# Attention in batches of four node groups, in one list over both layers, with eight probability buffers

### What does this kernel compute?

```python
for b in range(BLOCKS):                      # 2 layers
    q = split_heads(x @ wq[b].T)
    k = split_heads(x @ wk[b].T)
    v = split_heads(x @ wv[b].T)
    score = jnp.tanh(jnp.einsum('hnd,hmd->hnm', q, k))
    att = jnp.einsum('hnm,hmd->hnd', score, v)
    att = att.transpose(1, 0, 2).reshape(N, H)
    x = x + jax.nn.relu(att @ ffn_w[b].T + ffn_b[b])
fenzi = x @ x.T
...
cos_sim = jax.nn.softmax(fenzi / (fl @ fl.T), axis=-1)
top_v, top_i = jax.lax.top_k(cos_sim, TOPK)
...
```

### Which lines change?

A batch has four groups, six batches make a tile, and there are eight buffers of probabilities in place of six; the three score slots stay. TensorE goes through one list of all 72 batches of both layers: ahead of weighing a batch it scores the next one, also where that belongs to the next tile or layer. The small jobs get new places among the six batches, and ScalarE takes up its share of them after other groups.

```diff
-PROBS = 2 * SLOTS
-BATCHES = BLOCKS // SLOTS
+BATCH = 4
+PROBS = 2 * BATCH
+BATCHES = BLOCKS // BATCH
...
-                        if g == 5:
+                        if g == 7:
                             relu_of(b, t - 1, f)
-                        if b == 0 and g == 11:
+                        if b == 0 and g == 15:
                             k_hi_of(1, t - 1, f + 1)
-                        if b == 1 and g == 17:
+                        if b == 1 and g == 19:
                             unit_hi_of(t - 1, f + 2)
-                        if g == 20 and not isinstance(t, int):
+                        if g == 19 and not isinstance(t, int):
                             q_hi_of(t + 1, f + 3)
...
-                    pe.wait_ge(side_done, f)
-                    score_batch(t, 0)
-                    for k in range(BATCHES):
-                        if k == 1:
-                            feed(b, t - 1, f)
-                        if k + 1 < BATCHES:
-                            score_batch(t, k + 1)
-                        if k == 0:
-                            pe.wait_ge(att_kept, CREDIT + TILES * b + t)
-                        if k == 2 and b == 0:
-                            keys(1, f + 1)
-                        if k == 2 and b == 1:
-                            y_to_rows(f + 1)
-                        if k == 3 and b == 0:
-                            values(1, f + 2)
-                        if k == 4 and b == 1:
-                            unit_to_columns(t - 1, f + 2)
-                        if k == 5 and t < TILES - 1:
-                            queries(b, t + 1, f + 3)
...
-                        weigh_batch(t, k)
+            def score_batch(b, t, k):
+                for g in range(k * BATCH, (k + 1) * BATCH):
+                    score(b, t, g)
...
+            def jobs_before_scores(b, t, k):
...
+                else:
+                    f = job_f(b, t - 1)
+                    if k == 1:
+                        feed(b, t - 1, f)
+                    if k == 4 and t < TILES - 1:
+                        queries(b, t + 1, f + 3)
+                    if k == 4 and t == TILES - 1 and b == 0:
+                        queries(1, 0, first_q[1])
+
+            def jobs_before_weighing(b, t, k):
...
+                else:
+                    f = job_f(b, t - 1)
+                    if b == 0 and k == 2:
+                        keys(1, f + 1)
+                    if b == 1 and k == 2:
+                        y_to_rows(f + 1)
+                    if b == 0 and k == 3:
                         values(1, f + 2)
...
+                    if b == 1 and k == 3:
+                        unit_to_columns(t - 1, f + 2)
+
+            batches = [(b, t, k) for b in range(LAYERS) for t in range(TILES) for k in range(BATCHES)]
+            queries(0, 0, 0)
+            pe.wait_ge(side_done, first_q[0] + 1)
+            score_batch(0, 0, 0)
+            for i, (b, t, k) in enumerate(batches):
+                jobs_before_scores(b, t, k)
+                if i + 1 < len(batches):
+                    b1, t1, k1 = batches[i + 1]
+                    if k1 == 0:
+                        pe.wait_ge(side_done, job_f(b1, t1 - 1) if t1 else first_q[b1] + 1)
+                    score_batch(b1, t1, k1)
+                if k == 0:
+                    pe.wait_ge(att_kept, CREDIT + TILES * b + t)
+                jobs_before_weighing(b, t, k)
+                weigh_batch(b, t, k)
```

More of the change, by code:

```diff
@@ L525, in first @@
                     f = last_tile[b]
-                    if b == 0 and g == 5:
+                    if b == 0 and g == 7:
                         last_gate_of(f)
-                    if b == 0 and g == 14:
+                    if b == 0 and g == 15:
                         k_hi_of(0, TILES - 1, f + 3)
-                    if b == 1 and g == 5:
+                    if b == 1 and g == 7:
                         relu_of(0, TILES - 1, f)
-                    if b == 1 and g == 11:
+                    if b == 1 and g == 15:
                         k_hi_of(1, TILES - 1, f + 1)
-                    if g == 20:
+                    if g == 19:
                         q_hi_of(1, second_q[b])
@@ L542, in later @@
                     def later(g):
-                        if g == 5:
+                        if g == 7:
                             relu_of(b, t - 1, f)
-                        if b == 0 and g == 11:
+                        if b == 0 and g == 15:
                             k_hi_of(1, t - 1, f + 1)
-                        if b == 1 and g == 17:
+                        if b == 1 and g == 19:
                             unit_hi_of(t - 1, f + 2)
-                        if g == 20 and not isinstance(t, int):
+                        if g == 19 and not isinstance(t, int):
                             q_hi_of(t + 1, f + 3)
-                        if g == 20 and isinstance(t, int) and b == 0:
+                        if g == 19 and isinstance(t, int) and b == 0:
                             q_hi_of(0, first_q[1])
@@ L859, in _ @@
             pe.wait_ge(y0_cols, CREDIT + TILES - 1)
[L860 to L873, removed]
-                for k in range(BATCHES):
-                    if b == 0:
-                        if k == 1:
[L877 to L882, removed]
-                    if k == 4 and b == 1:
-                        values(1, f + 2)
-                    if k == 5:
-                        pe.wait_ge(side_done, second_q[b])
-                    if k + 1 < BATCHES:
-                        score_batch(0, k + 1)
-                    if k == 0:
[L890 to L899, removed]
-                            keys(1, f + 1)
[L901 to L906, removed]
-                    pe.wait_ge(side_done, f)
-                    score_batch(t, 0)
-                    for k in range(BATCHES):
-                        if k == 1:
-                            feed(b, t - 1, f)
-                        if k + 1 < BATCHES:
-                            score_batch(t, k + 1)
-                        if k == 0:
-                            pe.wait_ge(att_kept, CREDIT + TILES * b + t)
-                        if k == 2 and b == 0:
-                            keys(1, f + 1)
-                        if k == 2 and b == 1:
-                            y_to_rows(f + 1)
-                        if k == 3 and b == 0:
-                            values(1, f + 2)
-                        if k == 4 and b == 1:
-                            unit_to_columns(t - 1, f + 2)
-                        if k == 5 and t < TILES - 1:
-                            queries(b, t + 1, f + 3)
-                        if k == 5 and t == TILES - 1 and b == 0:
-                            queries(1, 0, first_q[1])
-                        weigh_batch(t, k)
-                for t in range(1, TILES):
-                    tile_t(t)
@@ new lines, in score_batch, with weigh_batch @@
+            def score_batch(b, t, k):
+                for g in range(k * BATCH, (k + 1) * BATCH):
+                    score(b, t, g)
+            def weigh_batch(b, t, k):
+                for g in range(k * BATCH, (k + 1) * BATCH):
+                    weigh(b, t, g)
+            def jobs_before_scores(b, t, k):
+                if t == 0:
+                    f = last_tile[b]
+                    if b == 0 and k == 1:
+                        last_gate(f)
+                    if b == 0 and k == 2:
+                        last_h2(f + 2)
+                    if b == 1 and k == 1:
+                        feed(0, TILES - 1, f)
+                    if k == 4:
+                        pe.wait_ge(side_done, second_q[b])
+                        queries(b, 1, second_q[b])
+                else:
[6 more added lines that the diff above has]
+                        queries(1, 0, first_q[1])
@@ new lines, in jobs_before_weighing @@
+            def jobs_before_weighing(b, t, k):
+                if t == 0:
+                    f = last_tile[b]
+                    if b == 0 and k == 1:
+                        last_f1(f + 1)
+                    if k == 2:
+                        keys(b, f + (3 if b == 0 else 1))
+                    if k == 3:
+                        values(b, f + (4 if b == 0 else 2))
+                else:
+                    f = job_f(b, t - 1)
+                    if b == 0 and k == 2:
+                        keys(1, f + 1)
+                    if b == 1 and k == 2:
+                        y_to_rows(f + 1)
+                    if b == 0 and k == 3:
+                        values(1, f + 2)
+                    if b == 1 and k == 3:
+                        unit_to_columns(t - 1, f + 2)
```

### What did one profiled run look like?

One profiled execution on the slowest core, in us unless ns is written; L12 is line 12 of the kernel. 1 busy time (PEld: TensorE's weight loads), 2 busy tenths in 40 slices (PEclk: granted clock), 3 DMA queues, 4 the chain that ended last, 5 costly groups with the idle time before them and its releaser, 6 DMA issues.

```text
span 1357.6 us, 18656 instructions
## 1 busy us (share of the span) xinstructions
PE 1262.7 (93%) x6096; PEld 813.0 (60%) x6096; DVE 748.7 (55%) x841; ACT 859.9 (63%) x1032; POOL 191.2 (14%) x248
## 2 busy tenths in 40 slices
PE   7899999999999999999998767659999999999996
PEld 6677744444444444444445555426887788888774
DVE  4777710000000010111018999987988988888996
ACT  3566645555555555565558987725777777777773
POOL 0400000000000000000002588860000000000332
PEclk9999999999999999999999888879999999999998
DMA  8578500000000100000005100148998889999993
GB/s 284 189 277 293 200 1 0 1 0 1 0 1 0 48 1 8 9 8 9 0 9 211 30 23 23 28 127 289 323 321 311 303 313 323 340 338 316 310 322 118
DMA packets 57825, 193.84 MB, mean 143 GB/s; under 512 B 7344, under 2 KB 11184, under 8 KB 57456
## 3 DMA queue, kind: packets, MB, share of 16 engines
q1 hardware_dynamic: 53776, 184.51, 38.9%
q0 software_dynamic: 2704, 6.03, 1.5%
q10 hardware_dynamic: 1296, 2.62, 0.5%
HBM read 189.99 MB, written 3.15 MB: 142 GB/s over the span
## 4 chain that ended last, share of the span: by engine, by line
PE 76%; DVE 9%; POOL 7%; issue 3%; DMA 3%; ACT 1%; SPq 0%; POOLq 0%; DVEq 0%; ACTq 0%
PE ps L802 19%; PE ps L795 16%; PE ps L695 10%; PE ps L693 10%; PE ps L694 10%; DVE top_i L1283 3%; DVE top_v L1281 3%; POOL gather L375 3%; DMA raw_cheb<-in_adj_t 2%; POOL plane_x L395 1%; POOL exp_stage L390 1%; PE ps L710 1%; DVE lo_cheb L1042 1%; PE ps L843 1%; PE ps L811 1%
## 5 line engine op out<-in xcount | busy, mean ns | idle before, releaser
L516 ACT ACTIVATE probs<-ps 128x1024 f32<-128x1024 f32 x288 | 273.0, 1029 | 209.4 <-PE ps L795 209.4
L1042 DVE TENSOR_TENSOR lo_cheb<-raw_cheb,hi_cheb 128x1024 fp32r<-128x1024 f32 x253 | 308.0, 1242 | 39.4 <-ACT hi_cheb L425 34.1
L425 ACT ACTIVATE hi_cheb<-raw_cheb 128x1024 fp32r<-128x1024 f32 x253 | 266.2, 1059 | 100.1 <-PE ps L695 67.5
L802 PE MATMUL ps<-probs,v_rows 128*64 128x512 f32 x1152 | 265.7, 600 | 0.0
L802 PEld LDWEIGHTS ps<-probs,v_rows 128*64 128x64 f32 x1152 | 75.2, 136 | 150.8 <-issue 118.3
L795 PE MATMUL ps<-q_hi,k_hi 64*128 64x512 f32 x576 | 125.3, 432 | 1.5 <-DVE q_lo L1042 1.5
L693 PE MATMUL ps<-hi_cheb,a_hi 128*128 128x512 f32 x288 | 118.1, 410 | 0.0
L795 PE MATMUL ps<-q_lo,k_hi 64*128 64x512 f32 x576 | 113.8, 392 | 0.0
L795 PE MATMUL ps<-q_hi,k_lo 64*128 64x512 f32 x576 | 113.3, 390 | 0.0
L695 PE MATMUL ps<-hi_cheb,a_lo 128*128 128x512 f32 x288 | 112.6, 391 | 0.0
L694 PE MATMUL ps<-lo_cheb,a_hi 128*128 128x512 f32 x288 | 112.4, 390 | 0.0
(11 more groups left out here) (160 smaller groups left out, 1792.8 us busy)
## 6 DMA issues: line engine op xcount, KB each, us to landing
raw_cheb<-in_adj_t SPq DMA_DIRECT2D x264, 512.0 KB, 5.3
raw_front<-in_adj_t SPq DMA_DIRECT2D x72, 512.0 KB, 4.8
adj_kept<-in_adj_t SPq DMA_DIRECT2D x6, 512.0 KB, 9.7
plane_x<-in_x_cols SPq DMA_DIRECT2D x6, 256.0 KB, 5.4
xh<-in_x_rows SPq DMA_DIRECT2D x1, 1536.0 KB, 10.7
plane_x<-in_x_rows ACTq DMA_DIRECT2D x1, 1536.0 KB, 7.6
y_scratch<-y_rows SPq DMA_DIRECT2D x6, 256.0 KB, 2.7
out_rows<-out_stage POOLq DMA_DIRECT2D x5, 256.0 KB, 4.4
```

The costliest lines, as they stand in the source:

```text
L425: return act.activation(dst, src, ACT.Copy)
L516: act.activation(probs[g % PROBS], ps[:, HEADS * s * TW:HEADS * (s + 1) * TW], ACT.Tanh).then_inc(tanh_done, 1)
L802: mm = pe.matmul(bank(6)[h * DH:(h + 1) * DH, :], v_rows[b][:, g * P + h * DH:g * P + (h + 1) * DH], probs[g % PROBS][:, h * TW:(h + 1) * TW],
L1042: return dve.tensor_tensor(out=dst, in0=a, in1=b.bitcast(F32), op=ALU.subtract)
```

### How fast was the old version?

| | us |
|---|---|
| median of three runs | 1357.88 |
| the profiled execution | 1359.25 |
| its span in the trace | 1357.6 |
| TensorE matmuls (PE) busy | 1262.7 (93%) |
| ScalarE (ACT) busy | 859.9 (63%) |
| VectorE (DVE) busy | 748.7 (55%) |
| tanh, 288 groups (L516) | 273.0, of 1029 ns each |
| weighing (L802) busy | 265.7 |
| scores (L795) busy | 125.3, 113.8 and 113.3 for the three terms |

### What happened to the run time?

The kernel now needs 0.6% less time.

The changed kernel takes 1349.61 us, the median of six runs (1347.11 to 1352.12), against 1357.81 us for the kernel before in the same comparison (1355.95 to 1359.34). The ratio is 0.994 with a 95% interval of 0.9924 to 0.9956: 8.2 us faster.

What follows compares the result with a forecast made beforehand. TensorE was taken to set the attention's time: a tile falls from 40.0 to 39.2 us, twelve tiles give 9.2 us, and the first takes back about 0.9. Predicted: 1349.3 us, 0.6% less, range 1345.5 to 1354.0.

Steps and rivals of the forecast that it cites:

- hold by tanh: Two scored batches in a row: tanh at 0.94 us a group is slower than scores at 0.70, so they take 4.83 us.
- TensorE sets the time of the attention: Through the attention TensorE runs one matmul after another with no wait of any length; the change leaves the matmuls alone.
- Two savings: In a tile's TensorE time: fewer turns between scores and weighing, and less holding by tanh; 40.0 us becomes 39.2.
- The two turns of a cycle: TensorE's switches between scores and weighing: three more weighed groups cost 2.58 us, leaving about 0.14 for each turn.
- The gain per tile: TensorE's time for a tile without small jobs falls from 40.0 to 39.2 us, 0.8 less.
- The cycle of four: Six equal cycles a tile, each with scores of 2.26 + 0.70 = 2.96 us and weighing of 0.14 + 4 x 0.86 = 3.58.
- The first tile: Start of attention: it alone still scores two batches in a row, eight groups at tanh's pace, taking back about 0.9 us.
- 9.2 gained and 0.9 given back: Twelve tiles give 9.2 us; the first tile's eight groups at the pace of tanh take back about 0.9.
- The strongest way to the other side: Each of 72 batches waits 0.25 us for its fourth score slot, 18 us in all, about 1367 us; slower had chance 0.04.
- The margin: A batch's fourth score needs the first's slot, freed by tanh with about 0.25 us to spare, less the signal.
- The places of the small jobs: Small jobs keep their lengths and get more room on the other engines, so no new wait is expected there.

### Why was the prediction right?

- Predicted were 1349.3 us, 0.6% less; measured were 1349.61, ratio 0.994 (0.9924 to 0.9956). The main cause is that a tile now has six even cycles of scoring four groups and weighing four, 6.57 us each, where it had six cycles of three at 4.99, six scores in a row at 4.83 and six weighings in a row at 5.30: 39.4 us in place of 40.1 without the small jobs. That saves turns of TensorE (from scores to weighing or back), and with the six scores in a row the hold by tanh goes: there a score waited until tanh had emptied its slot. From the queries of one tile to those of the next TensorE takes 43.68 us in place of 44.39 in the first layer, and 42.72 in place of 43.37 in the second.

- That TensorE sets the time of the attention was right: its busy time fell by 7.0 us, 1262.7 to 1255.7, with the same 6096 matmuls (about 1 us of it is a slower clock in the profiled run of the kernel before, told in the last section), and when its list was given more turns, in batches of two, the whole kernel went up to 1373.45 us.

- Two savings were named, fewer turns and no hold by tanh, and they pay in full only together. With the list joined over all tiles but batches of three, the kernel took 1356.92 us against 1356.13 before (ratio 1.0002, 0.9992 to 1.0011), and the tile 43.25 us: the hold is gone, and an eighth cycle, with two turns more, takes nearly all of it back. With batches of four but tile by tile, it took 1355.48 us (0.9992, 0.9982 to 1.0002), and the tile 43.22: fewer turns, but now eight scores in a row that tanh holds, in place of six. Together they take the tile to 42.72. The prediction summed the tile as a whole, so its sum holds this, but it did not say that either half alone would bring almost nothing.

- The two turns of a cycle were priced at about 0.30 us, 0.16 at the scores and 0.14 at the weighing. That was too low: with the list in batches of two, at 1373.45 us (ratio 1.013), a cycle takes 3.46 us against 4.99 in batches of three, which leaves 1.53 for a group and 0.40 for the two turns; with the steps seen inside a batch, 0.69 + 0.86 for a group, it is 0.34 to 0.36.
- The gain per tile was forecast at 0.77 us and measured at 0.71 in the first layer and 0.65 in the second. The cycle of four was put at 6.54 us and is 6.57, which costs 0.18 a tile; the six cycles of three before were put at 4.98 and are 4.99, which gives 0.06 of it back. With both, the rows give 40.07 - 39.42 = 0.65. The miss is in the four scores, 2.99 us in place of 2.96; weighing takes the forecast 3.58. The small jobs kept their length, 3.28 us a tile of the second layer before and after, and but for a late weight load at each fourth score (below) no new wait of TensorE came up in the attention.

- The first tile was to give back about 0.9 us, since it alone scores two batches in a row. It gives back less: its eight groups take 6.65 us, which is 0.67 more than two batches of 2.99 apart.

- That the time was met to 0.3 us is in part luck. From 1357.88 us, the forecast's own terms, 9.2 gained and 0.9 given back, lead to 1349.6 and not to the 1349.3 stated. The tiles gained 8.2 (six at 0.71 and six at 0.65), 1.0 less than forecast, and the first tile gave back 0.2 less. So the traces lead to 7.5 us and the medians to 8.2, and the interval of the ratio is itself about 4 us wide.

- The strongest way to the other side was that each fourth score waits 0.25 us for its slot, 18 us in all. It came only in a small part: the fourth score starts 0.69 us after the third, as any other, but the row behind its first one follows after 0.25 us in place of 0.23, some 1.4 us in all. The margin, put at 0.25 us less the signal, is not there. It was taken up to the start of the matmul, but the wait stands at the load of its weights, which elsewhere starts 0.23 us ahead of the matmul. That load is released by tanh, 0.36 us after the load before it in place of 0.23. A slower tanh would have cost more in each batch.

- The places of the small jobs were expected to cost nothing. For the queries no cost shows in the times: with them back behind the scores the kernel took 1348.70 us (0.9953, 0.9935 to 0.997), and a tile 42.63 us in place of 42.72. The other jobs were not moved one by one.

### What carries over to other kernels?

When an engine alternates between two kinds of work, price the turn by itself, from cycles of two sizes: here 3.46 us for two groups and 4.99 for three gave 1.53 a group and 0.40 a pair of turns. Check the split by a third size or by the steps inside a cycle, which here left 0.34. When a margin is read from a timeline of TensorE, take it at the weight load and not at the matmul: here that was the difference between 0.25 us and nothing. A larger batch pays only as long as the next engine keeps up inside it, so look at where batches stand back to back, here at the edges of tiles; joining the list there is what lets the larger batch pay. Where a change has two halves, run each alone: two halves that bring 0.1 and 0.2 us a tile brought 0.7 together.

### What did the runs show of the hardware that was not expected?

- The traces show how late a weight load may come. In the kernel before, the load of the fourth of six scores in a row comes 0.35 us after the load before it in place of 0.23 and still starts 0.11 us ahead of its matmul (492.65 and 492.76 us): the next row follows after 0.23 us, and nothing is lost. In the changed kernel the load of the fourth score mostly comes after 0.36 or 0.37 us and starts 0.09 or 0.08 ahead: the next row follows after 0.25 or 0.26. When the wait is longer and the load starts with the matmul, the score shows a first row of 0.50 us in place of 0.40, with the next 0.34 us later, as after a turn.

- The granted clock at the start of the attention is not the same in all runs. In the profiled run of the kernel before it is 0.50, the level of 1.2 GHz, from 175.50 to 178.50 us, and the first score rows are 0.63 us long in place of 0.40; the kernel with the joined list and batches of three shows the same, and in the other four the clock is 1.00 or the rows have their usual length, though TensorE waited 1.48 or 1.49 us just ahead of them in all six. In the kernel before, the first six groups took 5.86 us (175.84 to 181.70) and not 4.83, so about 1.0 us of the 9.1 between the two spans, 1357.6 and 1348.5, is this clock; no run shows that the change has a part in it. Stretches of the kernel before and of the changed one (window, its length, busy us of PE, PEld, DVE, ACT and POOL, the granted clock, then DMA):

```profile
175.50:178.50 3.00, 2.66 (x12) 2.17 (x14) 0.28 (x1) 0.97 (x1) 0.00 (x0) 0.50 0.00 0
```

```profile
175.00:178.00 3.00, 2.77 (x24) 2.14 (x24) 0.18 (x1) 1.76 (x2) 0.00 (x0) 1.00 0.00 0
```
